# Top-2 and FP4 stages on 14 tiles of 128 rows, row statistics spread over attention's slots

**Profiler page.** How to read it: one execution, slowest core, us unless ns; L and a number is a source line. 1 busy time by engine, 2 the same in 40 slices (tenths; PEclk the granted TensorE clock), 3 DMA queues, 4 the chain that set the end, 5 groups by cost and what they waited for, 6 DMA issues and landing times. The chain is left out here.

```text
span 1561.9 us, 39205 instructions
## 1 busy us (share of the span) xinstructions
PE 1384.5 (89%) x12076; PEld 1029.4 (66%) x12076; DVE 1161.4 (74%) x3805; ACT 701.3 (45%) x1677; POOL 432.6 (28%) x605
## 2 busy tenths in 40 slices
PE   5799999699779999999789789999979988968997
PEld 3588887456447777776455458888858877855655
DVE  7677777678678888888588767676756774659996
ACT  2466776433325555554333236666643223332221
POOL 2333324444434444444334323333220000000000
PEclk7799999799979999999799889999999998989999
DMA  5444444100033333332100033333335432310000
GB/s 151 111 124 115 117 123 144 53 29 0 1 104 90 83 81 81 81 81 55 28 0 0 1 106 91 96 95 90 103 119 165 152 101 81 106 40 7 12 12 18
DMA packets 114595, 118.91 MB, mean 76 GB/s; under 512 B 37097, under 2 KB 101868, under 8 KB 114412
## 3 DMA queue, kind: packets, MB, share of 16 engines
q1 hardware_dynamic: 114524, 118.01, 26.4%
HBM read 91.73 MB, written 26.23 MB: 76 GB/s over the span
## 5 line engine op out<-in xcount | busy, mean ns | idle before, releaser
L900 DVE TENSOR_REDUCE negm<-ps 112x1 f32<-112x375 f32 x512 | 259.3, 542 | 121.4 <-PE ps L1048 119.2
L697 ACT ACTIVATE p<-ps 125x448 f32<-125x448 f32 x432 | 229.4, 544 | 179.1 <-PE ps L1076 108.4
L1048 PE MATMUL ps<-kst,qst 96*112 96x375 f16 x768 | 233.6, 340 | 15.6 <-DVE negm L900 7.5
L1063 PE MATMUL ps<-qst,kst 112*125 112x224 f16 (+1 forms) x1152 | 212.2, 267 | 8.1 <-POOL qst L667 4.3
L667 POOL TENSOR_TENSOR qst<-m_row,diag 16x448 f16<-16x448 f16 x128 | 131.4, 1054 | 284.1 <-ACT m_row L763 280.9
L1457 PE MATMUL ps<-fw,xs_e 128*112 128x512 f16 x768 | 189.8, 387 | 0.0
L1063 PEld LDWEIGHTS ps<-qst,kst 112*125 112x125 f16 (+1 forms) x1152 | 149.8, 140 | 44.3 <-issue 10.2
L896 DVE CUSTOM_DVE_ANT_0 with_mask<-ps,mask_add 112x375 f16<-112x375 f32 x256 | 135.9, 546 | 17.3 <-issue 16.0
L884 DVE TENSOR_SCALAR ps<-ps 125x448 f32<-125x448 f32 x192 | 120.9, 630 | 25.4 <-PE ps L1063 24.0
L1457 PEld LDWEIGHTS ps<-fw,xs_e 128*112 128x112 f16 x768 | 97.4, 133 | 55.1 <-issue 3.6
L971 PE MATMUL ps<-ctxT,wkv_split 128*128 (+1 forms) x576 | 117.2, 345 | 14.8 <-DVE wkv_split L796 11.0
(11 more groups left out here) (235 smaller groups left out, 2514.2 us busy)
## 6 DMA issues: line engine op xcount, KB each, us to landing
k_split<-ks SPq DMA_DIRECT2D x48, 375.0 KB, 3.7
kst<-k_split SPq DMA_DIRECT2D x96, 187.5 KB, 3.0
fw<-in_w SPq DMA_DIRECT2D x16, 1024.0 KB, 7.0
qst<-q_split SPq DMA_DIRECT2D x96, 112.0 KB, 2.4
kst<-k_split SPq DMA_DIRECT2D x96, 93.8 KB, 2.7
stage<-in_ctxT SPq DMA_DIRECT2D x16, 375.0 KB, 3.9
ctxn<-in_ctx SPq DMA_DIRECT2D x16, 375.0 KB
q_split<-qs SPq DMA_DIRECT2D x96, 56.0 KB, 2.5
```

The lines of the kernel that those rows point to most:

```text
L697: act.activation(p[P_OF[hg]][:, kt, :], ps[0:KR, BK_ST + n % 2, 0:4 * S], ACT.Exp).then_inc(s_exp, 1)
L900: dve.tensor_reduce(g.negm[1 - par][:, h:h + 1], scored, AX_X, ALU.max, negate=True).then_inc(s_max, 1)
L1048: mm = pe.matmul(ps[0:S, BK_S + h % 2, 0:SK], g.q_stack[q][0:96, h, :], g.k_stack[q][0:96, h // 2, :], start=True, stop=True)
L1063: mm = pe.matmul(bank[:, 2 * r * S:2 * (r + 1) * S], g.k_stack[par][0:rows, pr, kt * KR:(kt + 1) * KR], g.q_stack[par][0:rows, 2 * pr:2 * ...
```

**Old kernel.**

- median of 3 runs: 1567.74 us (1562.06 to 1568.62)
- profiled execution: 1564.15 us
- span of its profile: 1561.9 us
- TensorE (PE) busy: 1384.5 us, 89%
- weight loads (PEld): 1029.4 us, 66%
- VectorE (DVE) busy: 1161.4 us, 74%
- ScalarE (ACT) busy: 701.3 us, 45%
- GpSimd (POOL) busy: 432.6 us, 28%
- mean granted TensorE clock: 0.948
- moved to and from HBM: 91.73 MB read, 26.23 MB written

**Task.**

```python
x = x + tanh(g_xattn[0]) * L0_xattn(layernorm(x), ctx, ...)       # 16 heads
x = x + tanh(g_ffn[0]) * L0_ffn(layernorm(x), ...)                # top-2 of 8 experts
x = x + tanh(g_xattn[1]) * L1_xattn(layernorm(x), ctx, mask, ...) # 16 heads, clipped scores, mask
x = x + tanh(g_ffn[1]) * L1_ffn(layernorm(x), ...)                # top-2 of 8 experts
x = x + tanh(g_xattn[2]) * L2_xattn(layernorm(x), ctx, ...)       # 16 heads
x = x + tanh(g_ffn[2]) * L2_ffn(layernorm(x), ...)                # expert by position, dense
x = x + tanh(g_xattn[3]) * L3_xattn(layernorm(x), ctx, mask, ...) # one head
x = x + tanh(g_ffn[3]) * L3_ffn(layernorm(x), ...)                # FP4

def L0_ffn(x):
    top_gates, top_idx = top_k(softmax(x @ gate_w.T + gate_b), 2)
    expert_out = einsum('bsh,eoh->bseo', x, expert_w) + expert_b
    return (take_along_axis(expert_out, top_idx, 2) * top_gates).sum(2)

def L3_ffn(x):
    h = silu(fp4_linear(x, w_gate)) * fp4_linear(x, w_up)
    return fp4_linear(h, w_down)
```

**Patch.** In the top-2 stages and the FP4 stage, rows are worked on as 14 tiles of 128 rows. x gets a second copy in SBUF (`packed`, 128 by 14), and each row carries its mean and variance beside its 256 numbers. A batch is stored to DRAM when its statistics are there, and read back as tiles in three pieces; after the top-2 stage tiles are stored and read back as batches. The first piece is read near the end of the stage that writes the rows, the last one at the start of the next stage. In attention, rstd, shifts, first statistics and bias parts move into slots of turns 0 to 4 and of the last turn, the hardware loop shrinks from 6 to 3 trips, first-context and expert splits move, and memsets at the start are reordered. The dense and the one-head stage keep batches of 112.

```diff
+ROWS = 128
+NT = B * S // ROWS
+RW = D + 2
...
-        g.x = sb("x", [S, B, D], F32)
+        g.by_batch = Rows(sb("x", [S, B, RW], F32), S)
+        g.packed = Rows(sb("packed", [ROWS, NT, RW], F32), ROWS)
+        g.x = g.by_batch.x
+        g.dram_rows = [nc.dram_tensor(f"rows{i}", (B * S, RW), F32, kind="Internal").ap() for i in range(2)]
...
+class Rows:
+    def __init__(self, tile, rows):
+        self.rows, self.all = rows, tile
+        self.x, self.meanvar = tile[:, :, 0:D], tile[:, :, D:RW]
+
+TILES_READ = ((0, 10), (10, 12), (12, NT))
+BATCHES_READ = ((0, 11), (11, 13), (13, B))
+
+def store_batch(sp, g, b):
+    sp.dma_start(g.dram_rows[0][bass.ds(b * S, S), :], g.by_batch.all[:, b, :]).then_inc(g.s_batches, 16)
+
+def store_tile(sp, g, t):
+    sp.dma_start(g.dram_rows[1][bass.ds(t * ROWS, ROWS), :], g.packed.all[:, t, :]).then_inc(g.s_packed, 16)
+
+def read_tiles(sp, g, move, n, stored):
+    first, last = TILES_READ[n]
+    assert last * ROWS <= stored * S
+    sp.wait_ge(g.s_batches, 16 * (move * B + stored))
+    sp.dma_start(g.packed.all[:, first:last, :], g.dram_rows[0][first * ROWS:last * ROWS, :]
+                 .rearrange("(t p) d -> p t d", p=ROWS)).then_inc(g.s_tiles[n], 16)
+
+def read_batches(sp, g, move, n, stored):
+    first, last = BATCHES_READ[n]
+    assert last * S <= stored * ROWS
+    sp.wait_ge(g.s_packed, 16 * (move * NT + stored))
+    sp.dma_start(g.by_batch.all[:, first:last, :], g.dram_rows[1][first * S:last * S, :]
+                 .rearrange("(b p) d -> p b d", p=S)).then_inc(g.s_back[n], 16)
...
@@ attention, loop
-        for i in range(-3, 1):
+        for i in range(-3, 5):
             body(Turn(i // 2, i % 2), stages(i))
-        pairs = (B - 4) // 2
-        full = stages(1)
+        pairs = (B - 10) // 2
+        full = stages(5)
@@ attention, sync engine
+            if not first:
+                read_batches(sp, g, layer - 1, 2, NT)
...
-                    if first and isinstance(i, int) and i == B - 2:
+                    if first and isinstance(i, int) and i == B - 5:
                         load_experts(sp, a, g, layer, 1)
+                if layer < 2 and not (isinstance(i, int) and i < 2):
+                    if isinstance(i, int) and i in (B - 2, B):
+                        read_tiles(sp, g, layer, (i - B + 2) // 2, i - 2)
+                    held(sp, g, s_rows, i)
+                    store_batch(sp, g, i - 2)
...
+            if layer < 2:
+                held(sp, g, s_rows, B + 1)
+                store_batch(sp, g, B - 1)
@@ attention, GpSimd
-                low_of_first_context()
-                pool.wait_ge(s_ctx_lo, 1)
...
-                if layer < 2 and isinstance(i, int) and i in (B - 2, B - 1):
-                    pool.wait_ge(s_mstack, (i + 1) * HG)
-                    pieces = (0, 1) if i == B - 2 else (2, 3)
-                    split_experts(pieces)
...
+                if layer < 2 and isinstance(i, int) and i in (B - 4, B - 3):
+                    pieces = (0, 1) if i == B - 4 else (2, 3)
+                    pool.wait_ge(s_qsplit, i + 3)
+                    split_experts(pieces)
@@ attention, VectorE
             if first:
                 dve.memset(g.m_stack[0][:, 0:H // KC, :], 0.0).then_inc(s_zero, 1)
-                for r in range(2):
-                    step(dve.memset(g.k_flat[r][M_ROW:S, :].bitcast(F32), TWO_ONES))
-                    step(dve.memset(g.v[r][:, :, :, HD:32], 1.0))
-                step(dve.memset(g.ones[:, :], 0.0))
-                step(dve.memset(g.bo_rows[:, :], 0.0))
-                step.sync()
-                step(dve.memset(g.ones[0:3, :], 1.0))
-                dve.wait_ge(s_bo_in, 16)
-                bias_parts()
+                put_ones(0)
                 weight_low(0)
+                context_low(0, 0)
                 means(0)
...
+            def in_between(i, s):
+                if i == 0 and s <= BIAS_PARTS - 1:
+                    bias_part(s)
...
+                if first and i in (2, 4):
+                    if s % 2 == 0 and s // 2 < RSTD_PARTS:
+                        rstd_part(dve, g, step, g.by_batch, *X_LOADS[i // 2 + 1], s // 2)
...
+                if not first and i in (2, 3):
+                    n = (s - CALM) + (0 if i == 2 else SLOTS - CALM)
...
+                    if s >= CALM and n < RSTD_PARTS:
+                        rstd_part(dve, g, step, g.by_batch, BATCHES_READ[1][0], B, n)
...
+                if i == B - 1:
...
+                    if s == STATS_AHEAD:
+                        if layer < 2:
+                            dve.wait_ge(g.s_tiles[0], 16 * (layer + 1))
...
+                        row_rstd(dve, g, step, rows, *ahead)
+                        first_rows(dve, g, step, rows)
...
+                if first and isinstance(i, int) and i == -2:
+                    put_ones(1)
...
+                    weight_low(1)
+                if first and isinstance(i, int) and i == -1:
+                    means(1)
+                    row_rstd(dve, g, step, g.by_batch, *X_LOADS[1])
+                    shifts(0, X_LOADS[1][1])
...
-                    else:
-                        row_rstd(dve, g, step, EARLY, B)
-                        shifts(0, B)
-                        bias_parts()
@@ top-2 stage
                 clear_stale(sp, g)
+                read_tiles(sp, g, layer, 1, B)
+                read_tiles(sp, g, layer, 2, B)
                 load_attention(sp, a, g, layer + 1)
...
+                def body(turn):
+                    i = turn.i
+                    if isinstance(i, int) and i in (NT - 3, NT - 1):
+                        read_batches(sp, g, layer, (i - NT + 3) // 2, i - 1)
+                    held(sp, g, s_rows, i + 1)
+                    store_tile(sp, g, i - 1)
+                skewed(Steps(sp, s_dve), 0, 1, NT, pairs, body)
...
                     if isinstance(i, int) and i == 0:
-                        row_rstd(dve, g, step, EARLY, B)
-                    if isinstance(i, int) and i == B - 2:
-                        row_rstd(dve, g, step, 0, EARLY)
-                    if isinstance(i, int) and i == B - 1:
-                        first_rows(dve, g, step)
-                skewed(step, 2 * (4 + 3 + 8 + layer), -2, B, 6, body)
+                        dve.wait_ge(g.s_tiles[1], 16 * (layer + 1))
+                        dve.wait_ge(g.s_tiles[2], 16 * (layer + 1))
+                        row_rstd(dve, g, step, rows, TILES_READ[1][0], NT)
+                    if isinstance(i, int) and i == NT - 1:
+                        first, last = BATCHES_READ[0]
+                        dve.wait_ge(g.s_back[0], 16 * (layer + 1))
+                        row_rstd(dve, g, step, g.by_batch, first, last)
+                        step(row_shift(dve, g, g.by_batch, first, last))
+                        first_rows(dve, g, step, g.by_batch)
+                skewed(step, 2 * (4 + 2 + 8 + layer), -2, NT, pairs, body)
...
-                    split_products(ps[0:S, BANK + n, :], lambda l, c: xs[par][:, l, c, :],
+                    split_products(ps[:, BANK + n, :], lambda l, c: xs[par][:, l, c, :],
                                    lambda r, c: ews[:, r, c, n * 512:(n + 1) * 512]).then_inc(s_e, 1)
@@ FP4 stage
-            row_rstd(dve, g, step)
-            dve.scalar_tensor_tensor(out=shift[:, :], in0=g.meanvar[:, :, 0], scalar=-1.0, in1=g.rstd[:, :],
-                                     op0=ALU.mult, op1=ALU.mult).then_inc(s_shift, 1)
...
+                if isinstance(i, int) and i == -1:
+                    dve.wait_ge(g.s_tiles[1], 16 * 3)
+                    dve.wait_ge(g.s_tiles[2], 16 * 3)
+                    row_rstd(dve, g, step, rows_of, TILES_READ[1][0], NT)
+                    row_shift(dve, g, rows_of, TILES_READ[1][0], NT).then_inc(s_shift, 1)
...
-            skewed(step, 2 * 6, -2, B + 1, 5, body, start=3)
+            skewed(step, 2 * 6, -2, NT + 1, pairs, body, start=3)
```

More of the change, by code:

```diff
@@ L132, in build @@
         g.dve = nc.vector
-        g.rstd = sb("rstd", [S, B], F32)
-        g.newton = sb("newton", [S, 4, B], F32)
-        g.shift = sb("row_shift", [S, B], F32)
+        g.rstd = sb("rstd", [128, B], F32)
+        g.newton = sb("newton", [128, 4, B], F32)
+        g.shift = sb("row_shift", [128, B], F32)
         g.gates = sb("gates", [128, 8], F32)
@@ L148, in build @@
         g.s_aw = [sem(f"attention_weights{i}") for i in range(3)]
+        g.s_batches, g.s_packed = sem("batches_in_dram"), sem("tiles_in_dram")
+        g.s_tiles = [sem(f"tiles_read{i}") for i in range(3)]
+        g.s_back = [sem(f"batches_read{i}") for i in range(3)]
         g.s_wn = sem("fp4_weights")
@@ L197, in clear_stale, with row_stats @@
         sp.sem_clear(g.stale)
-def row_stats(dve, g, step, b, parts=(0, 1, 2)):
+class Rows:
[20 more added lines that the diff above has]
+                 .rearrange("(b p) d -> p b d", p=S)).then_inc(g.s_back[n], 16)
+def row_stats(dve, g, step, rows, b, s_rows, parts=(0, 1, 2)):
+    p = rows.rows
```

(191 more changed lines are left out.)

311 lines of the change are left out of this document (148 added, 163 removed).

**Estimate beforehand.** TensorE was taken to bound the top-2 stage (busy all 39 us) and VectorE FP4 (35.6 of 39). 1567.7 - 44.7 (turns) + 4 (wider copies) + 5 (moves) - 6 (starts) = 1526 us; predicted 1525, between 1508 and 1543.

**Outcome.** The edit saved 3.4% of the run time.

The changed kernel takes 1510.49 us, the median of 4 runs (1507.96 to 1518.21), where the kernel before took 1564.9 us in the runs beside it (1558.65 to 1568.62). The ratio is 0.9664, with a 95% interval from 0.9613 to 0.9716: it is faster. The profiled execution took 1518.21 us, the slowest of the four, at a mean granted clock of 0.94; its span is 1516.4 us.

What follows compares the result with a forecast made beforehand.

Steps and rivals of the forecast that it cites:

- the three small terms: Wider transposes and copies give back about 4 us, five DRAM moves cost 5 us, spread statistics and starts gain 6 us.
- Two turns less in each of three loops: Top-2 loops of layers 0 and 1 and FP4 loop: 14 turns instead of 16, saving 12.6 + 13.6 + 18.6 = 44.7 us.
- wider transposes and copies: In the tiled loops: blocks grow from 112 to 128 columns, 0.1 us a turn over 42 turns, about 4 us back.
- Five moves through DRAM: Between stages: rows mostly travel while attention or experts still work, so 1 us for each move, 5 us.
- The spread statistics and reordered starts: Over all stages: spreading rstd, bias parts and start-up memsets shortens serial starts, 6 us gained.
- The way to a slower time: Stage seams stall, 11 us exposed at each of five moves (store, read, queued stacked keys): about 1574 us; slower 0.03.
- The sum of 1526 us: Whole kernel: 1567.7 - 44.7 + 4 + 5 - 6 = 1526 us.

Runs made afterwards that it cites:

- run 14: Not a run label: "run" is a verb here, the top-2 and FP4 loops of the changed kernel run 14 turns instead of 16.

**Why the prediction was right, point by point.**

The main cause: the top-2 loops of two layers and the FP4 loop run 14 turns instead of 16, and a turn on 128 partitions takes what a turn on 112 takes, to within 0.05 us. With everything of the change in place but 16 tiles of 112 rows the kernel took 1557.7 us, and the changed kernel on the same chip 1513.7 us: 44.0 of the 50.1 us between the kernel before and the changed one there. The prediction said 1525 us, and 1510.49 lies in its range of 1508 to 1543, 2.5 us above the lower end: the mechanism was right, and the three small terms came out off, all to the same side.

- Two turns less in each of three loops were summed to 44.7 us from the loops' periods of 6.29, 6.78 and 9.29 us. The runs showed 44.0 us net, and 12.7, 12.4 and 17.8 us from the first to the last update of the three stages. This step held, and so did its reason, that neither engine pays per partition: GpSimd's update of x took 0.72 us on 112 x 256 and on 128 x 256 elements.
- About 4 us were given back for wider transposes and copies, 0.1 us a turn. This was too much: the steady turns went from 6.24, 6.78 and 9.23 us to 6.28, 6.82 and 9.27, and 42 turns with 0.04 us more each give 1.7 us.
- Five moves through DRAM were counted at 1 us each, 5 us. With the moves and without them the kernel with 16 turns took 1557.7 and 1556.55 us: 1.1 us, within the spread of the runs. One stall was found in the trace: TensorE stood idle for 2.57 us in the last turn of the one-head stage, ahead of a product whose context load was issued behind the 1,290 KB read of rows and moved its first packet 5.6 us after the issue. The last two updates of x in that stage are 7.2 to 9.4 us apart with the moves and 4.0 without, so the moves cost 3 to 5 us there, and the 1.1 us for all of them holds only to within the spread of the runs.
- The spread statistics and reordered starts were to give 6 us. With them alone the kernel took 1556.55 us against 1563.81: 7.3 us. That the size is near is luck in part, since it is what is left of a gain and a loss that the prediction did not see. Up to the last update of layer 0's attention 14.2 us are gained with them alone. 8.6 of these come before the first update: the first product starts at 8.38 us and not at 11.01, and from 39 to 78 us TensorE is busy for 35.3 us at a granted clock of 0.92, where it was 30.4 us at 0.78. In the first 39 us, to which the prediction pointed, it is busy for 19.5 us and not for more than the 22.1 of before. Another 6 us come from the turn before the last, which takes 12.76 us and not 18.71, now that GpSimd no longer splits the experts' weights between the rows that it stacks for the last batches (read from the traces; no run took these parts from each other). In layer 1's attention 8.6 us are lost. Some 6.3 of them are the rstd steps of turns 2 and 3: moved to slots where GpSimd is idle, they let the two turns fall from 45.5 to 39.2 us. The rest lies in the last turns, by their lengths, and was not tried.
- The way to a slower time, 11 us of stall at each of five moves, did not come about: by the medians all moves together cost 1.1 us. By the prediction's own terms it would have given 1576 us and not the 1574 that it names.

The sum of 1526 us lies 15.5 us above 1510.49. On the chip of the later runs the drop was 50.1 us where the sum had 41.7: the turns net of their growth gave 44.0 and not 40.7, the moves took 1.1 and not 5, the starts gave 7.3 and not 6, together 8.5 us. The starting point adds 2.8 us, since the sum starts from 1567.7 and the kernel before took 1564.9 us in more runs. The remaining 4 us are the distance between two sets of runs, with drops of 54.4 and 50.1 us.

**What to carry to other kernels.**

Where a loop's period does not depend on how many partitions are filled, count the turns: packing 16 batches of 112 rows into 14 tiles of 128 saved two whole turns per loop here, and the repacking through DRAM, started turns ahead of its use, cost 1.1 us by the medians against 44, less than the runs could tell from nothing. Price such a change by the loop's own period, and test the repacking by itself at the old tile count. When small steps are spread into the slots of a pipeline, look at what the other engines do in those slots: 14 tiny instructions cost 6.3 us over two turns, since half of them stood beside GpSimd's products. And look at what is issued behind a large read on the same queue: here a load that the last turn needed stood there, and TensorE was idle for 2.57 us. Whether issuing it ahead of the read helps was not tried.

**What the runs showed of the hardware that was not expected.**

VectorE instructions on 112 x 5 elements with two inputs in SBUF took 0.16 us while GpSimd was idle and 0.88 to 1.00 us while GpSimd ran products of about 1.03 us each from SBUF; a chain of dependent ones paid this once per instruction. A VectorE instruction on 128 x 375 elements, with one tile and one value per partition as inputs, took 0.40 us in the same stretch, about as long as it takes alone; the product that started beside it took 1.27 us. That one tile as input is safe does not follow: in the kernel before the same instruction once took 1.17 us, when it started just behind such a product (start and duration in us):

```profile
510.57 3.12 POOL L667 TENSOR_TENSOR mst<-m_row,mask_diag 32x448 f16<-32x448 f16 x3 [10.44 <-ACT m_row L763]
510.65 1.17 DVE L926 TENSOR_SCALAR mask_add<-mask_in,far 128x375 f16<-128x375 int32 x1 [0.40 <-issue]
```

On the instructions with two inputs, the Trainium skill, "SBUF — State Buffer", section "Who interferes with whom", says that a VectorE instruction with two SBUF inputs contends with a GpSimd instruction that reads SBUF, over a port pair that it calls an exclusive lock; the trace agrees, with 0.96 against 0.16 us.

A weight load of 128 columns of float16 took less time than one of 112. These are the experts' loads of the kernel with 16 tiles of 112 rows, and then of the changed kernel: busy us and mean ns of one.

```profile
L1613 PEld LDWEIGHTS ps<-fw,xs_e 128*112 128x112 f16 x768 | 97.0, 132 | 54.6 <-issue 2.7
```

```profile
L1613 PEld LDWEIGHTS ps<-fw,xs_e 128*128 128x128 f16 x672 | 65.4, 100 | 66.4 <-issue 6.9
```

132 ns fell to 100 ns, and the steady turn stayed at 6.24 and 6.28 us in layer 0, so the loads were not what the turn waited for. The Trainium skill, "TensorE: Matmul & The Clock Gate", section "Weight-path perf modes — Fast Weight Load (FWL) and DoubleRow", says that fast loading is on when the number of weights is 128 and the type is not float32; the trace agrees that the 128-column load is the shorter one, by a quarter.
